# Layer norm ahead of a recurrence: per-token variance in columns, reciprocal root on GpSimd, spread by TensorE

## What was changed

The variance leaves TensorE as a column per tile ([128 tokens, 2]) and no longer spread over 128 partitions. VectorE adds epsilon and copies it out of PSUM; GpSimd takes the reciprocal root by an integer guess and three Newton steps (14 operations); TensorE spreads the result over the channels by two products with the identity; VectorE multiplies. ScalarE keeps a copy of the centred rows in SBUF and no longer computes logarithm and exponential. The hops behind the variance come five slots later, and the recurrence runs 142 slots behind the gather. The names of the new semaphores are left out below.

```diff
     NPAIR = IMG // 2
     NGX = NG * NPAIR
     SLOTS = 16
-    SHIFT = 9
+    SHIFT = 14
+    RSQRT_GUESS = 0x5F3759DF
+    NEWTON = 3
     LAG = IMG * SLOTS + SHIFT
     BLOCK = 16
     HELD = 3
     KEEP_BUSY = 16
+    OPS = 1 + 4 * NEWTON
     RING = 4
     PER_TRIPLE = PER_BANK * CHUNKS
     UNITS = G * TRIPLES * PER_TRIPLE
...
     turned = [sb(f"turned{k}", [C, TILE]) for k in range(2)]
     w_out, b_out = sb("w_out", [C, C]), sb("b_out", [C, 1])
     w_cent, b_cent, centring, row_mean = sb("w_centred", [C, C]), sb("b_centred", [C, 1]), sb("centring", [C, C]), sb("row_mean", [C, 1])
-    sq, rstd, v = (sb(n, [C, 2, TILE]) for n in ("squares", "rstd", "v"))
+    sq, cent, v = (sb(n, [C, 2, TILE]) for n in ("squares", "centred", "v"))
+    var, half_var, rstd, part = (sb(n, [TILE, 2]) for n in ("variance", "half_variance", "rstd", "newton_part"))
     wu, wv, bias = sb("u_w", [C, NG, C]), sb("v_w", [C, NG, C]), sb("gate_bias", [C, NG])
     gx = [sb(f"gate_inputs{k}", [C, NG, IMG, TILE]) for k in range(2)]
     hs = [sb(f"hidden{k}", [C, TILE, IMG]) for k in range(2)]
     gate_c, tc, hc = (sb(n, [C, IMG]) for n in ("gate_c", "tanh_cell", "hc"))
...
     ig, cell = state_bank[:, 0:IMG], state_bank[:, IMG:2 * IMG]
     turn_at = mix_bank[:, 0:TILE]
     cent_at = mix_bank[:, 2 * TILE:4 * TILE]
-    var_at = mix_bank[:, 0:2 * TILE]
+    var_at = mix_bank[:, 0:2]
+    wide_at = mix_bank[:, 0:2 * TILE]
 
     def own_tokens(b, j):
 
...
                 pool.wait_ge(s_add, START + 3 * n + 3)
                 pool.tensor_tensor(folded[k][:, g, :], by[:, 0, :], by[:, 8, :], ALU.add).then_inc(s_fold, 1)
 
+            def inverse_std(pair):
+                n = count(OPS * pair + 1)
+                pool.wait_ge(s_var_sb, START + pair + 1)
+                pool.wait_ge(s_wide, START + pair)
+                pool.tensor_scalar(half_var[:, :], var[:, :], -0.5, None, ALU.mult).then_inc(s_newton, 1)
+                pool.tensor_scalar(rstd[:, :].bitcast(I32), var[:, :].bitcast(I32), -0.5, float(RSQRT_GUESS), ALU.mult, ALU.add).then_inc(s_newton, 1)
+                next(n)
+                for k in range(NEWTON):
+                    pool.wait_ge(s_newton, START + next(n))
+                    pool.tensor_tensor(part[:, :], rstd[:, :], rstd[:, :], ALU.mult).then_inc(s_newton, 1)
+                    pool.wait_ge(s_newton, START + next(n))
+                    pool.tensor_tensor(part[:, :], part[:, :], half_var[:, :], ALU.mult).then_inc(s_newton, 1)
+                    pool.wait_ge(s_newton, START + next(n))
+                    pool.tensor_scalar(part[:, :], part[:, :], 1.5, None, ALU.add).then_inc(s_newton, 1)
+                    pool.wait_ge(s_newton, START + next(n))
+                    pool.tensor_tensor(rstd[:, :], rstd[:, :], part[:, :], ALU.mult).then_inc(s_newton if k < NEWTON - 1 else s_rstd, 1)
+
             def residual(b, j, lo, hi):
 
                 pool.wait_ge(s_x, START + IMG * j + b + 1)
...
                 for b in range(IMG):
                     for g in range(G):
                         fold(IMG * j + b, g)
+                        if g == 2 and b % 2 == 0 and j + b:
+                            inverse_std((IMG * j + b) // 2 - 1)
                         if j > 1 and g == G // 2:
                             residual(b, j - 2, 0, TILE)
+            inverse_std(S.TILES // 2 - 1)
             for b in range(IMG):
                 residual(b, TPI - 2, 0, TILE)
             for b in range(IMG):
...
 
             def variance(pair):
                 pe.wait_ge(s_sq, START + 2 * pair + 2)
-                pe.matmul(var_at, core.mean_w[:, :], sq[:, :, :].rearrange("c b t -> c (b t)"), start=True, stop=True).then_inc(s_var, 1)
+                for b in range(2):
+                    mm = pe.matmul(var_at[:, b:b + 1], sq[:, b, :], core.mean_w[:, 0:1], start=True, stop=True)
+                mm.then_inc(s_var, 1)
+
+            def widen(pair):
+                pe.wait_ge(s_rstd, START + pair + 1)
+                for b in range(2):
+                    mm = pe.matmul(wide_at[:, b * TILE:(b + 1) * TILE], rstd[:, b:b + 1].broadcast_to([TILE, C]), core.ident[:, :], start=True, stop=True)
+                mm.then_inc(s_wide, 1)
 
             def gate(pair, n, g):
                 if n == 0:
...
                 if q % 2:
                     if s == 5:
                         variance(q // 2)
-                    if s == 7:
+                    if s == 10:
+                        widen(q // 2)
+                    if s == 12:
                         gate(q // 2, 0, CG)
                         gate(q // 2, 1, 0)
-                    if s == 8:
+                    if s == 13:
                         gate(q // 2, 2, 1)
 
             def last_step(t):
...
                 j, b = divmod(q, IMG)
                 act.wait_ge(s_out, START + q + 1)
                 act.activation(own_tokens(b, j), turn_at, ACT.Identity, bias=b_out[:, 0:1]).then_inc(s_x, 1)
+                act.activation(cent[:, b % 2, :], cent_at[:, b % 2 * TILE:(b % 2 + 1) * TILE], ACT.Identity, bias=b_cent[:, 0:1])
                 act.activation(sq[:, b % 2, :], cent_at[:, b % 2 * TILE:(b % 2 + 1) * TILE], ACT.Square, bias=b_cent[:, 0:1]).then_inc(s_sq, 1)
-
-            def inverse_std(pair):
-                flat = rstd[:, :, :].rearrange("c b t -> c (b t)")
-                act.preload_act_table_set(LOG_EXP)
-                act.wait_ge(s_var, START + pair + 1)
-                act.activation(flat, var_at, ACT.Ln, bias=core.norm.eps[1e-5][:, 0:1]).then_inc(s_ln, 1)
-                act.wait_ge(s_ln, START + pair + 1)
-                act.activation(flat, flat, ACT.Exp, scale=-0.5).then_inc(s_rstd, 1)
-                act.preload_act_table_set(SIG_TANH)
 
             def gate_input(pair, n, g):
                 j, p = divmod(pair, NPAIR)
...
                 if s == 4:
                     store_x(q)
                 if q % 2:
-                    if s == 5:
-                        inverse_std(q // 2)
-                    if s == 7:
+                    if s == 12:
                         gate_input(q // 2, 0, CG)
                         gate_input(q // 2, 1, 0)
-                    if s == 8:
+                    if s == 13:
                         gate_input(q // 2, 2, 1)
 
             act.preload_act_table_set(SIG_TANH)
...
                                   AX.X, ALU.add).then_inc(s_sum, 1)
 
             def normalise(pair):
-                dve.wait_ge(s_rstd, START + pair + 1)
-                dve.scalar_tensor_tensor(out=v[:, :, :].rearrange("c b t -> c (b t)"), in0=cent_at, scalar=b_cent[:, 0:1],
-                                         in1=rstd[:, :, :].rearrange("c b t -> c (b t)"), op0=ALU.add, op1=ALU.mult).then_inc(s_v, 1)
+                dve.wait_ge(s_wide, START + pair + 1)
+                dve.tensor_tensor(v[:, :, :].rearrange("c b t -> c (b t)"), cent[:, :, :].rearrange("c b t -> c (b t)"), wide_at, ALU.mult).then_inc(s_v, 1)
+
+            def keep_variance(pair):
+                dve.wait_ge(s_var, START + pair + 1)
+                dve.wait_ge(s_rstd, START + pair)
+                dve.tensor_scalar(var[:, :], var_at, 1e-5, None, ALU.add).then_inc(s_var_sb, 1)
 
             def slot(q, s, t):
                 first, *others = range(triples_by(s - 1), triples_by(s))
...
                 if s == 1:
                     sum_window(q, 1)
                 if s == 6 and q % 2:
+                    keep_variance(q // 2)
+                if s == 11 and q % 2:
                     normalise(q // 2)
 
             dve.sem_inc(s_product, AHEAD)
```

More of the change, by code:

```diff
@@ L713, in gather_samples @@
     (s_par, s_own, s_far, s_hot_far, s_zero, s_centre, s_mean, s_hot, s_gathered, s_product, s_add, s_fold, s_sum, s_turn, s_copy, s_out, s_x, s_sq, s_var,
-     s_ln, s_rstd, s_v, s_gmm, s_gx, s_pre_c, s_pre_io, s_gate_c, s_gate_io, s_ig, s_cell, s_tc, s_h, s_hc, s_res) = (core.sem(f"dg_{n}") for n in (
+     s_var_sb, s_newton, s_rstd, s_wide, s_v, s_gmm, s_gx, s_pre_c, s_pre_io, s_gate_c, s_gate_io, s_ig, s_cell, s_tc, s_h, s_hc, s_res) = (core.sem(f"dg_{n}") for n in (
         "params", "own_cells", "cell_distance", "one_hot_far", "zero", "centring", "bias_mean", "one_hot", "gathered", "products", "added", "folded", "summed", "turned",
-        "turned_copied", "out_product", "x", "squares", "variance", "log", "rstd", "v", "gate_products", "gate_inputs", "preact_c", "preact_io",
+        "turned_copied", "out_product", "x", "squares", "variance", "variance_kept", "newton", "rstd", "rstd_wide", "v", "gate_products", "gate_inputs", "preact_c", "preact_io",
         "gate_c", "gate_io", "ig", "cell", "tanh_cell", "hidden", "hc", "residual"))
```

## The program it belongs to

```python
def _layernorm(x, axis=-1, eps=1e-05):
    m = jnp.mean(x, axis=axis, keepdims=True)
    v = jnp.var(x, axis=axis, keepdims=True)
    return (x - m) / jnp.sqrt(v + eps)
...
def step(carry, xs):
    h, c = carry
    xi_t, xf_t, xg_t, xo_t = xs
    i_t = jax.nn.sigmoid(xi_t + h @ V_i)
    f_t = jax.nn.sigmoid(xf_t + h @ V_f)
    g_t = jnp.tanh(xg_t + h @ V_c)
    o_t = jax.nn.sigmoid(xo_t + h @ V_o)
    c_new = h * c + i_t * g_t
    h_new = o_t * jnp.tanh(c_new)
    return ((h_new, c_new), h_new)
...
t = t + recurrence(_ln_t(t), U_i, V_i, b_i, ...)
```

## The kernel as it stood

| | before |
|---|---|
| time, median of 3 runs (lowest to highest) | 5943.2 us (5943.04 to 5968.95) |
| the profiled execution's own time | 5943.42 us |
| its span | 5941.3 us |
| mean granted TensorE clock | 0.872 of full speed |
| busy: TensorE, VectorE, ScalarE, GpSimd | 4702.5, 3281.5, 2702.2, 2581.1 us |
| from 892 to 2200 us: the same four | 1272.74, 901.93, 722.35, 839.30 us of 1308 |
| from 2200 to 3440 us: the same four | 1209.72, 827.59, 676.95, 753.92 us of 1240 |
| table loads on the two lines of the hop | 32 and 32, 1283 ns each |
| first and last recurrence step (tanh of its first gate) | 1086.2 and 3722.6 us |

### One profiled run, no edit

The page is one execution under the profiler, slowest core; times in us unless marked ns, Lnnn a source line. Parts: engine busy times, 40 slices in busy tenths (PEclk is TensorE's granted clock), DMA queues, the critical chain, the costliest instruction groups (busy, mean ns, idle before and its releaser), DMA issues. The chain is left out here.

```text
span 5941.3 us, 122279 instructions
## 1 busy us (share of the span) xinstructions
PE 4702.5 (79%) x45770; PEld 4005.5 (67%) x45770; DVE 3281.5 (55%) x8799; ACT 2702.2 (45%) x6650; POOL 2581.1 (43%) x2967
## 2 busy tenths in 40 slices
PE   5666659999999999999999988787334369585596
PEld 3333359999999999999999988332331269333595
DVE  2554557766666666666666633666896435124121
ACT  2333335555555555555555522343323246224585
POOL 1433448666666666666666600001331264301644
PEclk9555579999999999999999999898767689798797
DMA  1111134333333333333333200000000334112232
GB/s 42 62 44 49 61 115 148 119 116 100 114 101 114 102 114 100 114 103 113 100 114 110 84 1 2 4 0 2 0 0 15 113 105 113 33 48 58 89 101 73
DMA packets 290128, 445.35 MB, mean 75 GB/s; under 512 B 41348, under 2 KB 186886, under 8 KB 281350
## 3 DMA queue, kind: packets, MB, share of 16 engines
q1 hardware_dynamic: 273158, 403.95, 21.2%
q0 software_dynamic: 16384, 33.59, 1.9%
HBM read 340.06 MB, written 97.39 MB: 74 GB/s over the span
## 5 line engine op out<-in xcount | busy, mean ns | idle before, releaser
L896 PE MATMUL bank<-dg_table,dg_one_hot 128*128 128x144 bf16 x27648 | 1904.7, 227 | 12.6 <-ACT dg_one_hot L1005 10.3
L896 PEld LDWEIGHTS bank<-dg_table,dg_one_hot 128*128 128x128 bf16 x27648 | 1829.1, 101 | 31.5 <-issue 13.9
L1077 DVE TENSOR_TENSOR dg_products<-bank,dg_weight 128x432 f32<-128x432 f32 x1536 | 917.7, 601 | 54.3 <-POOL dg_folded L843 33.2
L834 POOL TENSOR_TENSOR dg_products<-dg_products 128x576 f32<-128x576 f32 x512 | 719.5, 1405 | 385.3 <-DVE dg_products L1077 202.7
L837 POOL TENSOR_TENSOR dg_products<-dg_products 128x288 f32<-128x288 f32 x512 | 406.6, 794 | 505.0 <-DVE dg_one_hot L1063 504.5
L1047 DVE TENSOR_TENSOR bank<-bank,dg_gate_c 128x8 f32<-128x8 f32 x1024 | 178.0, 174 | 788.9 <-ACT bank L969 780.9
L1000 ACT ACTIVATE dg_cell_distance<-dg_index,dg_minus_cell 128x1152 bf16<-128x1152 bf16 x384 | 478.5, 1246 | 20.4 <-DMA dg_index<-cell_index 20.4
L971 ACT ACTIVATE dg_tanh_cell<-bank 128x8 f32<-128x8 f32 x1024 | 181.4, 177 | 652.3 <-DVE bank L1050 652.3
L1005 ACT ACTIVATE dg_one_hot<-dg_cell_distance 128x1152 bf16<-128x1152 bf16 x384 | 444.9, 1158 | 50.8 <-PE bank L896 49.9
L876 PE MATMUL bank<-dg_hidden,dg_v_w 128*128 128x8 f32 x2048 | 355.6, 246 | 79.0 <-DVE dg_hidden L1055 68.9
L876 PEld LDWEIGHTS bank<-dg_hidden,dg_v_w 128*128 128x128 f32 x2048 | 316.5, 192 | 132.9 <-DVE dg_hidden L1055 126.8
(11 more groups left out here) (425 smaller groups left out, 8509.8 us busy)
## 6 DMA issues: line engine op xcount, KB each, us to landing
dg_index<-cell_index SPq DMA_DIRECT2D x512, 288.0 KB, 3.3
dg_table<-window_table SPq DMA_DIRECT2D x64, 1728.0 KB, 9.0
tap_weight<-df_weight SPq DMA_DIRECT2D x16, 1296.0 KB, 4.8
dg_weight<-tap_weight SPq DMA_DIRECT2D x64, 324.0 KB, 9.3
window_table<-df_windows SPq DMA_DIRECT2D x16, 864.0 KB, 3.5
ex_slot_inputs<-ex_slots_in SPq DMA_DIRECT2D x40, 256.0 KB, 3.7
ex_slots_in<-ex_slot_inputs SPq DMA_DIRECT2D x40, 256.0 KB
ex_slot_outputs<-ex_slots_out SPq DMA_DIRECT2D x40, 256.0 KB, 2.4
```

Source lines behind the costliest of these rows:

```text
L834: pool.tensor_tensor(by[:, 0:4, :], by[:, 0:4, :], by[:, 4:8, :], ALU.add).then_inc(s_add, 1)
L896: mm = pe.matmul(bank(tri)[:, at * UNIT:(at + 1) * UNIT], hot[n % HELD][c][:, tap * TILE:(tap + 1) * TILE], table[k][:, c, g, e, :], start ...
L1077: dve.tensor_tensor(prod[n % 2][:, m * PER_BANK:(m + 1) * PER_BANK, :].rearrange("p t (w c) -> p (t w) c", c=GC), bank(TRI * q + tri)[:, 0 ...
```

## Measured

Slower: a run takes 1.8% more time than it did.

The kernel before took 5946.2 us in the median of eight executions (lowest 5943.0), the changed one 6060.3 us (6055.1 to 6063.3, eight executions). The ratio is 1.0182, with a 95% interval of 1.0166 to 1.0199; the medians differ by 114 us. The forecast was 5938 us, in a range of 5908 to 5968 us. In the profiled executions the span grew from 5941.3 to 6061.8 us and the mean granted TensorE clock fell from 0.872 to 0.850.

A forecast was written before the change was run, and what follows sets the result against it. The prediction took TensorE, near 99% busy, to set the pace. Removed wait, spreading products, extra end steps and GpSimd stall summed as 5943 - 54 + 16 + 9 + 25 = 5939 us; forecast 5938 us, range 5908 to 5968 us.

The forecast's parts named there:

- five more steps after the gather: After the gather: five more recurrence steps 2.06 us apart, 10 us, less 1 us for five earlier slots without a step.
- case for a slower kernel: Late fold also overlaps VectorE's one-hot writes, each pair loses 2.5 us: about 5984 us; slower by over 0.5%, chance 0.16.
- The removed wait: TensorE's wait for hidden state (1.64 us) and normalised rows (0.28 us): 1.92 us removed in 28 of 32 pairs, 54 us.
- GpSimd's chain of 14 small operations: Between two GpSimd folds: 3.7 us per pair, next fold about 3 us late, 0.9 us new stall, 25 us over 28.
- The first four pairs: Pairs outside the 28 that meet a running recurrence: spreading products counted over all 32, GpSimd stall only over 28.
- The spreading products: On TensorE: two products of 128 columns per pair, together 0.5 us, 16 us over 32 pairs.
- the sum: Whole kernel: 5943 - 54 + 16 + 9 + 25 = 5939 us; no change that counts, within 0.5%, chance 0.66.

## Looking back

### Why the prediction was wrong

**The main cause.** The change made the kernel 114 us slower because TensorE's granted clock fell from 1.00 to 0.50 in the stretch after the gather, where the last 142 recurrence steps run alone, each followed by 16 filler products whose results nobody uses. Steps went from 2.06 to 3.11 us apart for most of it, and these 142 steps took 414.5 us instead of 316.9. With 18 fillers per step instead of 16 and nothing else altered, the clock was at 1.00 from 3468 us on, the 142 steps took 318.4 us and the kernel 5965.4 us, 95 us less than 6060.3.

**The step that failed: five more steps after the gather at 2.06 us each, 10 us.** It took the step's length from before as given and multiplied it by five. But 2.06 us was only true at full clock, and the clock there was held up by fillers, with TensorE idle for 0.21 us in each step. The five-slot lag alone, put into the kernel before with its old norm, gave 6072 us and half the clock; one filler fewer in the kernel before gave 6017 us. The profile before had what was needed to suspect this: the constant that keeps TensorE busy, a granted clock of 0.80 between 3400 and 3450 us as the gather runs out, and 1.00 after it. The price of a fall stood there too: in its last three steps, at half clock, the 16 fillers take 2.08 us in place of 1.16 and steps are 3.11 us apart. The prediction's case for a slower kernel was a larger GpSimd stall, 5984 us; it never named the clock.

**The removed wait, put at 1.92 us per pair of tiles, 54 us.** The direction was right and the size too small. Each tile of the gather is cut into 16 slots, one recurrence step in each. The slot with the table loads and the wait for them lost 2.16 us, the one behind it became 0.42 us longer, and the one with two gate products lost 1.25: 3.0 us per pair, 84 us over the 28 pairs that meet a running recurrence. After many of those waits the old kernel also ran a few microseconds at half clock (a slot's gather products 3.01 us in place of 1.85). From 1100 to 3400 us the granted clock is 0.99 before and 1.00 after.

**GpSimd's chain of 14 small operations, put at 3.7 us and 0.9 us of stall per pair.** The mechanism was as forecast: the fold behind the 14 operations comes late, VectorE waits 1.46 us for it in the middle of a step, TensorE after it. The chain takes 4.15 us. With 8 of the 14 operations left out, the two slots concerned became 1.76 us shorter per pair, 49 us over 28, twice the 25 us forecast.

**The first four pairs, put at 2 us for their spreading products and at nothing for GpSimd.** Before the recurrence starts a slot is shorter, and a later fold shows in full. While the first three pairs pass, from the third tile to the ninth, the distance between the folds of the two kernels grows from 1.3 to 18.0 us, over 5 us per pair and so more than the 4.15 us of the chain. With the longer lag alone the recurrence starts at 1094.5 us, and with the whole change, at the same slot, at 1120.6 us: 26 us later. With 8 of the 14 operations left out it began 18.7 us earlier. The prediction priced GpSimd only where TensorE was the bound.

**The spreading products, put at 0.5 us per pair.** Right: with the shorter chain, the slot that holds them takes 2.85 us against 2.32 for a bare one, 0.53.

**Without the clock the sum would still have been optimistic.** With 18 fillers the change costs 25 us (ratio 1.0038, interval 1.0024 to 1.0053), where 5 us less had been forecast; the last step of the recurrence comes 20.9 us later than in the kernel before. The first four pairs make up this difference, with 27 us in that run. The five slots of lag cost 10 us there, close to the 9 forecast: 8.3 in the later start, and 1.5 because the last 142 steps take 318.4 us instead of 316.9. The first 881 steps take 16 us less, 2303.5 us instead of 2319.5, about what the sum's terms for them give (54 gained, 14 and 25 lost). That is luck: a gain of 84 us and a stall of 49 us were too small in the sum by 30 and 24 us. With one Newton iteration, and so a shorter chain, the change is a gain of 0.7% (0.9926, interval 0.9909 to 0.9942).

**What stays open.** What tips the clock at 16 fillers is known in part only. In the changed kernel the fall followed a step in which TensorE was idle for 0.56 us instead of 0.21. The kernel before had 0.56 us of idle at 3485, 3576, 3620 and 3711 us; three of them left its clock at 1.00, and behind the fourth it fell, too late to cost much. An idle time of 0.66 us near the start of the stretch left both clocks at 1.00. So the kernel before did not hold its clock safely either. With 18 fillers the idle times of 0.56 us shrink to 0.44, and no fall followed one. With the longer lag in the old kernel the clock fell at 3461 us, right behind a wait of 2.71 us at the end of the gather, and did not come back; in the kernel before a wait of the same length ended at 3444 us, and its clock was at 1.00 again from 3448 us. Why one such gap passes and the next does not, and why VectorE is late in the longer steps, no run here isolates.

The Trainium skill's page "TensorE: Matmul & The Clock Gate", Part 1, says that the throttled state is the default and activity releases it. The stretch without fillers agrees: granted clock 0.50 throughout, with TensorE busy 33 of 60 us. But a busy TensorE did not bring the clock back here: at half clock it was busy 60.00 of 60 us in one window after another, and the clock stayed at 0.50.

### What to carry to other kernels

A stretch in which filler work holds TensorE's clock has two prices per step, and a change that only moves or lengthens it can switch between them; read both prices from the profile, and try one or two fillers more and fewer before any such change is judged. An engine that looks idle enough on average must be asked two things: who waits for its next result, and where else in the kernel it is the bound. A chain of dependent operations on 128 x 2 elements cost its number times about 0.3 us on GpSimd: 14 of them took 4.15 us.

### What the runs showed of the hardware

- Half clock can last although TensorE never rests. The changed kernel's window from 3640 us, in the same columns as above:

```profile
3640.00:3700.00 60.00, 60.00 (x422) 59.82 (x420) 12.99 (x76) 9.87 (x57) 0.00 (x0) 0.50 0.00 1
```

- The edge is narrow. In steps of 2.06 us, 18 fillers (1.29 us) held the clock in three kernels, 16 (1.16 us) held it in one until three steps before the end and lost it in two, 15 lost it for most of the stretch. The kernel before, which holds it in its trace up to the last steps, took 6072.7 us in one of eight executions and 6072.1 us in one of seven later ones. The second had a mean granted clock of 0.841, where the other six had 0.868 to 0.873, so a fall of the clock agrees with it; for the first no clock is on record.
- On GpSimd an operation on 128 x 2 elements takes 0.19 to 0.22 us in the median of each line, single ones up to 0.52 us, and the next one that depends on it starts about 0.08 us after its end.
- A table load takes 1283 ns, the figure that the Trainium skill's page "ScalarE: Activation LUTs" gives under "What ACT_TABLE_LOAD costs". The same page of the Trainium skill adds about 1380 ns of drain per switch; here the logarithm starts at 2424.23 us, 1.29 us after the load started, so the trace shows no such gap behind it.
